# Second places for two replicated blocks of u, and a later state sum, in a bidirectional selective scan

### What does this kernel compute?

```python
def _selective_scan(x, x_proj_w, dt_proj_w, dt_proj_b, A_log, Dp):
    A = -jnp.exp(A_log)
    dbc = jnp.einsum('bld,nd->bln', x, x_proj_w)
    delta, Bm, Cm = jnp.split(dbc, [DT_RANK, DT_RANK + D_STATE], axis=-1)
    delta = jax.nn.softplus(jnp.einsum('blr,dr->bld', delta, dt_proj_w) + dt_proj_b)
    deltaA = jnp.exp(delta[..., None] * A)
    BX = delta[..., None] * Bm[:, :, None, :] * x[..., None]
    _, hs = jax.lax.associative_scan(comb, (deltaA, BX), axis=1)   # h = a*h + bx
    y = jnp.einsum('blds,bls->bld', hs, Cm)
    return y + Dp * x

xn = _layernorm(x, axis=-1)
s = scan(xn, first weights) + scan(xn[:, ::-1], second weights)[:, ::-1]
g = silu(ffn(xn))          # 128 -> 512 -> 512 -> 128, weights +1 or -1
out = x + s * g
```

### What does the change do?

`small` and `pos` get no buffers of their own: they are `delta` and `u`. The room goes to u_rep, where blocks 1 and 2 now also have a place for each direction. Their copies are asked for as block 0's are, in the unit after u; block 3's still two units before the last of the old direction. The waits that guard the shared buffers move to the step that now writes them first: ScalarE's evacuation of the delta product and its first write of `small`. On TensorE the sum over four units is placed one unit later, and VectorE's product with the gate one unit later too.

```diff
-    U_TWICE = 1
+    U_TWICE = 3
...
-        gate_y=U + 3, exp_1=U + 5, small_1=U + 6, skip_term=U + 5, softplus_1=U + 8, store_bc_1=U + 8)
+        gate_y=U + 4, exp_1=U + 5, small_1=U + 6, skip_term=U + 5, softplus_1=U + 8, store_bc_1=U + 8)
...
-        small = sb("small", [D, L])
         delta = sb("delta", [D, L])
-        pos = sb("pos", [D, L])
         u = sb("u", [D, L])
+        small, pos = delta, u
...
-                                if s == (AT["u_1" if d else "u_0"] + 1 if g < U_TWICE else first - 3 + (0, 1, 2, 0)[g]):
+                                if s == (AT["u_1" if d else "u_0"] + 1 if g < U_TWICE else first - 3):
                                     load_u(b, d, g)
...
             def softplus(b, d):
                 after(pool, log1p_ready, HALVES * (2 * b + d + 1))
-                after(pool, u_ready, HALVES * (2 * b + d))
-                for g in range(BLOCKS):
-                    after(pool, d_rep_loaded[slot_of(D_TWICE, 1 - d, g)], ...
                 pool.tensor_tensor(delta[:], small[:], pos[:], ALU.add).then_inc(delta_ready, 1)
...
                     after(act, delta_ready, phase)
                     after(act, small_ready, phase)
+                    if half == 0:
+                        for g in range(BLOCKS):
+                            after(act, u_rep_loaded[slot_of(U_TWICE, 1 - arg, g)], ...
                     act.activation(ez[:, cols(half)], src[:], ACT.Abs, bias=bias_dt[:, arg:arg + 1])
...
-            def exp_of(phase):
+            def exp_of(b, d):
+                phase = 2 * b + d
...
-                after(act, delta_ready, phase)
+                after(act, u_ready, HALVES * phase)
+                for g in range(BLOCKS):
+                    after(act, d_rep_loaded[slot_of(D_TWICE, 1 - d, g)], ...
                 act.activation(small[:], ez[:], ACT.Identity, scale=-0.5, bias=1.0).then_inc(slope_ready, 1)
...
             def delta_times_x(b, d, half, bank, use):
                 after(dve, delta_ready, 2 * b + d + 1)
-                if half == 0:
-                    for g in range(BLOCKS):
-                        after(dve, u_rep_loaded[slot_of(U_TWICE, 1 - d, g)], ...
                 after(dve, work_full[bank], use + 1)
...
-                    m = s - QUADS + 1
+                    m = s - QUADS
                     if m % QUADS == 3 and (now and m < UNITS or following and m >= UNITS):
                         sum_states(*((i, m) if m < UNITS else (i + 1, m - UNITS)))
```

More of the change, by code:

```diff
@@ L485, in softplus @@
                 after(pool, log1p_ready, HALVES * (2 * b + d + 1))
-                after(pool, u_ready, HALVES * (2 * b + d))
-                for g in range(BLOCKS):
-                    after(pool, d_rep_loaded[slot_of(D_TWICE, 1 - d, g)],
-                          16 * SL * (times_loaded(D_TWICE, b, 0, g) if d else times_loaded(D_TWICE, b - 1, 1, g)))
                 pool.tensor_tensor(delta[:], small[:], pos[:], ALU.add).then_inc(delta_ready, 1)
@@ L578, in evacuate @@
                     after(act, small_ready, phase)
+                    if half == 0:
+                        for g in range(BLOCKS):
+                            after(act, u_rep_loaded[slot_of(U_TWICE, 1 - arg, g)],
+                                  16 * SL * (times_loaded(U_TWICE, b, 0, g) if arg else times_loaded(U_TWICE, b - 1, 1, g)))
                     act.activation(ez[:, cols(half)], src[:], ACT.Abs, bias=bias_dt[:, arg:arg + 1])
@@ L644, in exp_of @@
                 after(act, e_ready, phase + 1)
-                after(act, delta_ready, phase)
+                after(act, u_ready, HALVES * phase)
+                for g in range(BLOCKS):
+                    after(act, d_rep_loaded[slot_of(D_TWICE, 1 - d, g)],
+                          16 * SL * (times_loaded(D_TWICE, b, 0, g) if d else times_loaded(D_TWICE, b - 1, 1, g)))
                 act.activation(small[:], ez[:], ACT.Identity, scale=-0.5, bias=1.0).then_inc(slope_ready, 1)
@@ L681, in units @@
                     if s == AT["exp_0"] and following:
-                        exp_of(2 * (i + 1))
+                        exp_of(i + 1, 0)
                     if s == AT["constants"] and not now:
@@ L685, in units @@
                     if s == AT["exp_1"] and following:
-                        exp_of(2 * (i + 1) + 1)
+                        exp_of(i + 1, 1)
             units(-1, opening, LEAD, UNITS + LEAD, now=False)
@@ L793, in delta_times_x @@
                 after(dve, delta_ready, 2 * b + d + 1)
-                if half == 0:
-                    for g in range(BLOCKS):
-                        after(dve, u_rep_loaded[slot_of(U_TWICE, 1 - d, g)],
-                              16 * SL * (times_loaded(U_TWICE, b, 0, g) if d else times_loaded(U_TWICE, b - 1, 1, g)))
                 after(dve, work_full[bank], use + 1)
```

### Where does the old version spend its time?

How to read it: one execution, slowest core, us unless ns; L and a number is a source line. 1 busy time by engine, 2 the same in 40 slices (tenths; PEclk the granted TensorE clock), 3 DMA queues, 4 the chain that set the end, 5 groups by cost and what they waited for, 6 DMA issues and landing times.

```text
span 1053.4 us, 11369 instructions
## 1 busy us (share of the span) xinstructions
PE 738.0 (70%) x2480; PEld 311.4 (30%) x2480; DVE 878.9 (83%) x928; ACT 682.3 (65%) x1093; POOL 869.1 (83%) x417
## 2 busy tenths in 40 slices
PE   3657777776777777776776777667776767767654
PEld 1223232332224332232322333142322323233311
DVE  5368898798978988988997989889898889978894
ACT  3454777568766776667776586666775677765552
POOL 3049898798978988798897989889897998979895
PEclk9878787789967977798888988889687988889886
DMA  2353736447372564638355472735636372654620
GB/s 62 85 160 113 211 101 182 134 115 219 106 198 84 167 191 105 179 104 208 111 161 162 124 219 93 189 106 154 204 105 179 100 213 91 169 157 122 199 81 20
DMA packets 71680, 149.69 MB, mean 142 GB/s; under 512 B 12904, under 2 KB 38376, under 8 KB 71664
## 3 DMA queue, kind: packets, MB, share of 16 engines
q1 hardware_dynamic: 71664, 149.52, 50.2%
HBM read 76.07 MB, written 6.29 MB: 78 GB/s over the span
## 4 chain that ended last, share of the span: by engine, by line
issue 26%; POOL 15%; PE 15%; DVE 15%; SPq 12%; ACT 9%; DMA 6%; DVEq 1%; POOLq 1%; ACTq 0%
DVE h L832 11%; SPq L330 9%; POOL ch L512 8%; POOL h L499 6%; DMA u_rep<-u 4%; PE work L965 4%; ACT decay L565 4%; PE work L972 2%; PE y L919 2%; DMA B_sb<-bc_rows 2%; SPq L335 1%; DVE h L810 1%; ACT h L589 1%; POOL small L481 1%; ACT ez L643 1%
## 5 line engine op out<-in xcount | busy, mean ns | idle before, releaser
L512 POOL TENSOR_TENSOR ch<-h,C_rep 128x1024 f32<-128x1024 f32 x256 | 602.0, 2367 | 111.7 <-DVE h L832 91.2
L832 DVE TENSOR_TENSOR_SCAN h<-decay,h 128x512 f32<-128x512 f32 x512 | 612.6, 1237 | 52.1 <-ACT decay L565 42.0
L565 ACT ACTIVATE decay<-d_rep,neg_A 128x512 f32<-128x512 f32 x512 | 346.1, 687 | 178.0 <-DVE h L832 168.9
L810 DVE TENSOR_TENSOR h<-u_rep,B_rep 128x1024 f32<-128x1024 f32 x176 | 211.9, 1204 | 75.6 <-DMA u_rep<-u 59.8
L499 POOL TENSOR_TENSOR h<-u_rep,B_sb 128x1024 f32<-128x1024 f32 x80 | 189.4, 2367 | 53.0 <-DMA u_rep<-u 53.0
L919 PE MATMUL y<-ch,gather 128*32 128x512 f32 x1024 | 164.1, 772 | 35.9 <-POOL ch L512 35.9
L965 PE MATMUL work<-h_hi,w 128*128 128x512 f32 x256 | 124.5, 486 | 19.1 <-DVE small L789 18.3
L965 PE MATMUL work<-h_lo,w 128*128 128x512 f32 x256 | 118.0, 461 | 0.0
L959 PE MATMUL work<-h_hi,minus_sign 128*128 128x512 f32 x64 | 38.7, 604 | 77.7 <-ACT h_hi L612 76.9
L589 ACT ACTIVATE h<-work,s_net 128x512 f32<-128x512 f32 x64 | 43.5, 679 | 61.4 <-PE work L965 61.2
L955 PE MATMUL work<-xnT,w 128*128 128x512 f32 x128 | 81.6, 725 | 0.0
(11 more groups left out here) (93 smaller groups left out, 676.9 us busy)
## 6 DMA issues: line engine op xcount, KB each, us to landing
d_rep<-delta SPq DMA_DIRECT2D x256, 128.0 KB, 3.2
u_rep<-u SPq DMA_DIRECT2D x256, 128.0 KB, 3.1
C_rep<-bc_rows SPq DMA_DIRECT2D x64, 512.0 KB, 4.2
B_sb<-bc_rows SPq DMA_DIRECT2D x64, 512.0 KB, 4.8
x_in<-in_x SPq DMA_DIRECT2D x8, 512.0 KB, 5.9
x_res<-in_x SPq DMA_DIRECT2D x8, 512.0 KB, 5.3
out<-x_res SPq DMA_DIRECT2D x16, 256.0 KB, 2.3
bc_rows<-bc SPq DMA_DIRECT2D x16, 128.0 KB, 2.9
```

What stands on the lines that cost most here:

```text
L512: pool.tensor_tensor(ch[:, s % NCG, :], h[:, s % NH, :], C_rep[:, t % RING, :], ALU.mult)\
L565: act.activation(decay[:, k, :], d_rep[:, slot, steps(s, k)[1]], ACT.Exp, scale=neg_A[:, d, at:at + 1])\
L810: dve.tensor_tensor(h[:, s % NH, :], u_rep[:, slot, :], B_rep[:], ALU.mult).then_inc(bx_ready, 1)
L832: dve.tensor_tensor_scan(into, a, into, initial, ALU.mult, ALU.add).then_inc(scanned[k], 1)
```

### How fast was the old version?

| quantity | value |
|---|---|
| median of 3 runs (lowest, highest) | 1057.49 us (1055.0, 1057.51) |
| profiled execution: time / span | 1055.25 us / 1053.4 us |
| VectorE busy | 878.9 us, 83% |
| GpSimd busy | 869.1 us, 83% |
| TensorE busy (matmul) | 738.0 us, 70% |
| ScalarE busy | 682.3 us, 65% |
| DMA queue 1 | 149.52 MB, 50.2% of 16 engines' span |

### What was expected?

The prediction took VectorE, waiting for u_rep copies at turns between scan directions, to hold the kernel. It summed 1057 - 44 (second places) + 11 (returning waits) - 5 (later sum) = 1019 us, between 1003 and 1038 us.

### What happened to the run time?

| | before | after |
|---|---|---|
| median | 1056.24 us (4 runs, 1052.43 to 1057.51) | 1098.91 us (4 runs, 1095.1 to 1100.55) |
| span of the profiled execution | 1053.4 us | 1093.3 us |
| mean granted TensorE clock | 0.836 | 0.805 |

What follows compares the result with a forecast made beforehand.

Steps and rivals of the forecast that it cites:

- The later sum gives some 5 us: On TensorE, moving the sum from in front of the product for u cuts VectorE's wait there: 5 us in all.
- VectorE holds the kernel: At each turn between scan directions VectorE sets the pace; GpSimd waits for its scans and follows a faster VectorE.
- The second places take away 44 us of waiting for u_rep: At 15 direction turns, early copies of blocks 1 and 2 remove VectorE's u_rep waits, 2.9 us each, about 44 us.
- A quarter of it, 11 us, comes back as other waits: After quicker turns, ScalarE, the B product and block 3's copy come closer to VectorE; 11 us of the 44 return.
- Sharing buffers only adds waits for events long past: Aliasing small and pos adds waits whose events lie several units back, and no work; no time was charged.
- The named way to slower, a burst of twelve copies that delays B and C: At every turn, twelve issues hold the queue 7.1 us, delaying block 3, B, C by 4.8 us: 1086 us; slower 0.06.

### Why was the prediction wrong?

The forecast was 1019 us; the kernel took 1098.91 us, 4.1% more than before. The main cause is the later sum over four units. TensorE works through its list in order, and one unit later the sum stands right in front of the product that replicates B for the next set of states, which VectorE needs at once. VectorE's waits for that product rose from 14.5 to 74.0 us. With only the sum and the gate's product moved, and no second places, the kernel took 1095.48 us beside 1053.29 us before, the whole loss; with the second places alone it took 1046.37 us. With the B product asked for ahead of the late sum it took 1063.55 us, and the waits for B went back to 15.0 us.

Step by step:

- **The later sum gives some 5 us.** This is the step that failed: a saving was forecast where the move cost 42 us. The prediction looked only at what the sum left (it stood in front of the net's last layer, and of the product for u at another unit) and not at what it was put in front of. The saving isn't there either: VectorE's wait for the product for u went from 16.5 to 17.6 us. The old place was worth more than it looked: at one set's first unit in each sequence (unit 12 of its 32) the sum filled 1.92 us in which TensorE had nothing else to do. Emptied, that gap became 2.89 us long, the granted clock fell to 0.50 in it, and the next four matmuls, of the last layer of the gate's network, took 3.77 us instead of 1.98 us. With the late sum, itself slowed to 2.78 us, behind them, VectorE waited 4.52 us for B, where it had not waited in the sequence read before. By the durations some 2.7 us of that are the lower clock, and the rest is the sum's place. With this one sum of the eight put back the kernel took 1077.26 us, which is nearly half of the loss.
- **VectorE holds the kernel.** This left TensorE's order of work out of account. TensorE was busy 70% of the span, and yet it had no room at that unit: before, the B product ended 0.12 us ahead of the instruction that reads it (352.98 and 353.10 us in one sequence), so the 4.44 us that came in front of it were paid by VectorE, and by GpSimd behind it. GpSimd's idle time before its product with C, for VectorE's scans, rose from 91.2 to 148.5 us.
- **The second places take away 44 us of waiting for u_rep.** Right: 45.3 us went (59.8 to 14.5 us).
- **A quarter of it, 11 us, comes back as other waits.** Too little. With the places alone, in the fastest of that kernel's runs, the waits for decay rose by 28.9 us (42.0 to 70.9), and the span fell by 18.8 us; by the medians the gain was 7 us, to 1046.37 us. So even without the later sum the forecast (1057 - 44 + 11, or 1024 us) would have been missed. ScalarE waits 18.1 us instead of 6.5 us for the delta product there, ahead of decays; that the late copies had hidden this before is likely, but not shown. What makes up the rest of the 28.9 us, and why this kernel's runs spread over 16 us, was not tried.
- **Sharing buffers only adds waits for events long past.** The traces bear it out in the steady part: with the places alone ScalarE waits for the copies of u before it writes there once, 15.2 us in the opening, where VectorE's first product with the gate comes no later (193.9 against 194.6 us). The sharing could not be run apart from the places.
- **The named way to slower, a burst of twelve copies that delays B and C,** named the right sign and nearly the size, 1086 us, for another reason. In the changed kernel it is GpSimd that reads the copies of C and, in its units, of B and of block 3. Its waits for copies of B and C fell from 14.4 to 4.5 us in total, and its one wait for u_rep stands in the opening, as before. With the second places alone, where no late sum hides them, its waits for copies of B and C came to 12.7 us, so the burst did not make them longer.

The Trainium skill ("PSUM — Partial Sum Buffer", Engine vs sequencer instructions) says that matmuls start and complete in program order. The traces agree: a B product that was due waited behind a sum of 2.78 us, and changing places with it is what brought the waits back to 15.0 us.

### What carries over to other kernels?

When an instruction on an in-order engine is moved to spare one wait, look at what it lands in front of, and at how little margin that work has: the timelines of the producer and its reader, side by side, show it, and the busy share doesn't. Ask also whether the old place was an idle gap; work that filled one cost nothing here, and on TensorE the clock stayed at 1.00 behind the filled gap and stood at 0.50 behind the empty one. And a change of two parts is best priced part by part: here one was worth some 7 us and the other cost 42.

### What did the runs show that was not expected?

In one empty gap of 2.89 us on TensorE, where a 1.92 us sum had left 1.03 us, the granted clock fell to 0.50, and it stayed there in the 3.77 us behind it; with that sum put back the gap was 1.04 us and the same four matmuls took 1.98 us again. Over the span the clock fell from 0.836 to 0.805 and the same matmuls took 779.0 instead of 738.0 us. And waits hid one another: with the late sum and the old places the u_rep waits fell from 59.8 to 26.8 us by themselves.
